# Attention scores of a six-layer decoder: from zero-padded pairs of heads to 64-row tiles, two score banks shared by self and cross attention

## The chip, the cores and the metric

The kernel runs on one core of a Trainium2 chip. The metric is device microseconds of one execution. Times below are microseconds (us) unless marked ns. PE is TensorE, DVE is VectorE, ACT is ScalarE, POOL is GpSimd.

## The reference

Four modules follow each other on `t` of shape (16, 128, 128) with a context of shape (16, 120, 64). Nearly all the time lies in the third, a decoder of six layers with 16 heads of width 64. For each layer and each batch element it computes

```python
# self attention, then cross attention, then feed-forward; each on a normalised t, each added to t
scores = einsum('bhqd,bhkd->bhqk', q, k) * D ** (-0.5)      # D = 64
scores = where(mask == 0, -1e9, scores)
attn   = softmax(scores)
o      = einsum('bhqk,bhkd->bhqd', attn, v)                 # heads side by side: 1024 wide
t      = t + o @ o_w + o_b
...
t      = t + relu(z @ w1 + b1) @ w2 + b2
```

The self scores of one head are a 128x128 product over 64 values, the cross scores a 128x120 product over 64 values.

## The kernel before

The decoder (`decoder`) is one loop over 96 units, six layers by 16 batch elements. One round `n` of the loop holds four stages of different units: queries, keys and values of unit n+1 (`qkv`), self attention of unit n (`sa`), cross attention of unit n-1 (`ca`), feed-forward of unit n-2 (`ff`). A round is the unit of time in what follows. Each engine runs its own instructions strictly in the order in which its block is written; nothing is scheduled by a planner. Semaphores join the engines: `need(...)` makes the engine wait for a count, and everything behind it on that engine waits too.

The sixteen heads of a stage go in four groups of four (`NG = 4`, `GH = 4`). A group g of self attention passes these helpers, and its cross twin passes the same ones with `ca_` in the name:

- PE `sa_scores(g)` (L999): scores into a PSUM bank. A pair of heads lies in the 128 rows of `qT[:, p, :]`, 64 rows each. Before, the keys `kT[:, p, 2, :]` hold head one in rows 0 to 63 of the first 128 columns, head two in rows 64 to 127 of the second 128 columns, and zeros elsewhere, so one matmul with 128 rows and 256 columns gives both heads. `ca_scores` (L1011) does this with 2x120 columns and three float32r products (high by high, high by low, low by high). Self scores have the bank `sc_b`, cross scores the bank `csc_b`; a new group waits until the masks of the group before have read the bank (`masked_done`, `cmasked_done`).
- DVE `mask` (L1446): adds the mask out of PSUM and takes the row minimum, one instruction a head.
- ACT `exps` (L1238): the exponentials of four heads, with their sums.
- DVE `over` (L1466): reciprocals of the sums; POOL `normalise` (L1329): the product with them.
- PE `sa_values(g)` (L1023, cross L1044): four transposes into the bank `pt_b`. It needs the group's normalised probabilities and `need(pT_ready[(g - 1) % NG], ...)`, since all groups share the one bank.
- ACT or DVE `take_pT(g)` (L1220, L1412): copies `pt_b` out and sets `pT_ready[g]`. Of self attention ACT takes groups 0, 1 and 3, DVE group 2.
- PE `sa_outputs(g)` (L1033, cross L1056): probabilities by values, two heads into the two partition halves of a bank, 64 columns of weights each; `take_oT` copies them out.

Between these stand `turn` (L959, one transpose of a normalised row block), the projections (L966, L983, L1066), `feed_up` and `feed_down` (L1081, L1089), and on DVE `add_out` (L1488, the sum with the residual), `centre` (L1435, the normalised rows), `take_ca_query` and `ca_query_low` (L1412, L1460: high and low part of the cross queries), `relu_up` (L1480).

Of the kernel before, what the change touches and what calls it, by code (L numbers as in the profile page):

```python
# [36 lines left out]
NP = H // 2  # L37
# [669 lines left out]
def decoder(nc, a, sb_, sem_, banks, t_all, ctxT, ctx_all, ident, started, ahead, l3_weights):  # L707
    with ExitStack() as ctx:
# [16 lines left out]
        keys_high, keys_low = (buf(f"keys_{k}", [128, 2, SC], F32R) for k in ("high", "low"))  # L725
        ctx_vals = buf("ctx_vals", [SC, CD])
        own_half = buf("own_half", [128, 2])

        qT, kT = buf("qT", [128, NP, S]), buf("kT", [128, NP, 2, S])
# [22 lines left out]
        class Norm:  # L752

            def __init__(self, name):
# [12 lines left out]
        halves_ready = sem("halves_ready")  # L767
        zeros_done, const_done, l3_in = sem("zeros_done"), sem("const_done"), sem("l3_loaded")
        sa_mask_set, ca_mask_set, keys_set, vals_set = (sem(k) for k in ("sa_mask_set", "ca_mask_set", "keys_set", "vals_set"))
        sc_done, masked_done, exp_done, part_done, probs_ready, pt_done, pT_ready, pv_done, oT_ready = (  # L770
            group_sems(f"sa_{k}") for k in ("scores_done", "masked_done", "exp_done", "part_done", "probs_ready",
                                            "probs_turned", "pT_ready", "pv_done", "oT_ready"))
        csc_done, cmasked_done, cexp_done, cpart_done, cprobs_ready, cpt_done, cpT_ready, cpv_done, coT_ready = (
            group_sems(f"ca_{k}") for k in ("scores_done", "masked_done", "exp_done", "part_done", "probs_ready",
                                            "probs_turned", "pT_ready", "pv_done", "oT_ready"))
        q_done, k_done, v_done, q_ready, v_ready = (
            [sem(f"sa_{k}{i}") for i in range(2)] for k in ("q_done", "k_done", "v_done", "q_ready", "v_ready"))

        k_ready = [[sem(f"sa_k_ready{i}_{half}") for half in range(2)] for i in range(2)]
        cq_done, cq_high_ready, cq_ready = (  # L780
            [sem(f"ca_{k}{i}") for i in range(2)] for k in ("q_done", "q_high_ready", "q_ready"))
# [5 lines left out]
        sc_b, csc_b, pt_b, cpt_b, pv_b, cpv_b = banks[0:6]  # L787
# [6 lines left out]
             ("key", (k_ready[0][0], k_ready[0][1]), 2),  # L794
# [7 lines left out]
             ("key", (k_ready[1][0], k_ready[1][1]), 2),  # L802
             ("value", (v_ready[1],), 2)),
        )

# [49 lines left out]
        with nc.Block() as block:  # L855
# [75 lines left out]
            def _(pe):  # L931
                pe.wait_ge(const_done, 1)

                def body(n, at):
# [5 lines left out]
                    def bank(i, name):  # L940


                        users = bank_users[i]
                        at = [u[0] for u in users].index(name)
                        if isinstance(n, int):
                            for k, (_, copied, offset) in enumerate(users):
                                for s in copied:
                                    wait(pe, s, min(n + offset - (k >= at), N))
                        else:
                            _, copied, offset = users[at - 1]  # L950
                            for s in copied:
                                need(s, offset - (at == 0))
                        return pj[i]
# [37 lines left out]
                    def sa_scores(g):  # L991

                        need(q_ready[g // 2], sa_now)
                        need(k_ready[g // 2][0], sa_now)
                        need(k_ready[g // 2][1], sa_now)
                        need(masked_done[(g - 1) % NG], sa_now if g else sa_now - 1)
# [6 lines left out]
                    def ca_scores(g):  # L1003
                        need(cq_ready[g // 2], ca_now)
                        need(keys_set, ca_now)
                        need(cmasked_done[(g - 1) % NG], ca_now if g else ca_now - 1)
                        for j in range(2):
                            p = 2 * g + j
                            parts = ((cqT_high, keys_high), (cqT_high, keys_low), (cqT_low, keys_high))
                            for i, (q, k) in enumerate(parts):  # L1010
                                last = nc.tensor.matmul(csc_b[:, j * 2 * SC:(j + 1) * 2 * SC], q[:, p, :], k[:, :, :],  # L1011
                                                        start=(i == 0), stop=(i == 2))
                        last.then_inc(csc_done[g], 1)
# [84 lines left out]
                    if run_sa:  # L1098
                        sa_scores(1)
# [3 lines left out]
                    if run_sa:  # L1103
                        sa_scores(2)
# [4 lines left out]
                    if run_ca:  # L1109
                        ca_scores(0)  # L1110
                    if run_ff:
                        feed_up()
                    if run_sa:
                        sa_scores(3)
                        sa_outputs(0)
                        sa_values(1)
                    if run_ca:
                        ca_scores(1)
# [5 lines left out]
                    if run_ca:  # L1124
                        ca_scores(2)
                    if run_qkv:
                        turn(sa, qkv_now, pt_b, pT_ready[NG - 2])
                    if run_ca:
                        ca_values(0)
# [8 lines left out]
                    if run_ca:  # L1138
                        ca_scores(3)
# [24 lines left out]
            def copies_out(need, copy):  # L1164
# [17 lines left out]
                def take_ca_query(i):  # L1182
# [3 lines left out]
                    need(csc_done[2 * i + 1], ca_now - 1)  # L1186
                    copy(cqT_high[:, 4 * i:4 * i + 4, :], pj[i][:, :].rearrange("p (c q) -> p c q", c=4)).then_inc(cq_high_ready[i], 1)

                def take_query(i):

                    need(q_done[i], qkv_now)
                    need(sc_done[2 * i + 1], qkv_now - 1)
                    copy(qT[:, 4 * i:4 * i + 4, :], pj[i][:, :].rearrange("p (c q) -> p c q", c=4), -(D ** -0.5)).then_inc(q_ready[i], 1)

                def take_key(i, half):
# [3 lines left out]
                    need(sc_done[2 * i + 1], qkv_now - 1)  # L1199
                    rows = slice(half * D, (half + 1) * D)  # L1200
# [387 lines left out]
```

## Time and profile before

| what | value |
|---|---|
| runs | 2940.33 us median of 3 (2934.49 to 2940.45) |
| profiled execution, first to last instruction | 2934.2 us (the nearest run took 2934.49) |
| mean granted TensorE clock | 0.990 |
| PE busy | 2868.0 us, 98% of the span, 22096 matmul records |
| PE weight loads busy | 2345.2 us, 80% |
| DVE / ACT / POOL busy | 69% / 72% / 45% |
| self score matmuls (L999) | 1536 records |

A float32 matmul shows as two records on PE, a float32r product as one. A record's duration contains the drain of the array, so records overlap; the step from one start to the next is what it costs in a row. In the timelines a row starts with the start and the duration; `x8` means that eight records are merged into the row, whose duration runs from the first start to the last end.

### The profile page before, as it was taken

How to read it: one execution, taken by the hardware profiler on the slowest of the kernel's cores; microseconds unless marked ns; L12 is line 12 of the kernel's file. 1: busy time of each engine (PE TensorE's matmuls, PEld its weight loads, DVE VectorE, ACT ScalarE, POOL GpSimd, SP SyncE). 2: the span in 40 equal slices, each digit the busy share in tenths (PEclk: the TensorE clock that was granted, in tenths of full speed). 3: DMA queues.
4: the chain of work that ended last, by engine and by line, in shares of the span. 5: the costliest groups of instructions: out<-in, count | busy, mean ns of one | idle time of the engine just before them, and what ended most of it. 6: DMA issues, size and time to landing. Idle time of an engine off the chain costs nothing. (4 is left out here: it accounts for less than half of the span.)

```text
span 2934.2 us, 77376 instructions
## 1 busy us (share of the span) xinstructions
PE 2868.0 (98%) x22096; PEld 2345.2 (80%) x22096; DVE 2021.9 (69%) x9789; ACT 2124.2 (72%) x8121; POOL 1326.2 (45%) x2155
## 2 busy tenths in 40 slices
PE   7699999999999999999999999999999999999997
PEld 5578888888888888888888888888888888888876
DVE  4476767767676777767677776767777676767764
ACT  2377777777777777777777777777777777777773
POOL 2344444444444444444444444444444444444441
PEclk9899999999999999999999999999999999999997
DMA  6400000100000010000000000010000010000000
GB/s 151 108 2 0 0 0 0 37 16 0 0 0 0 21 31 0 0 0 0 21 31 0 0 0 0 0 42 11 0 0 0 0 37 16 0 0 0 0 0 15
DMA packets 55345, 39.60 MB, mean 13 GB/s; under 512 B 20140, under 2 KB 49940, under 8 KB 55316
## 3 DMA queue, kind: packets, MB, share of 16 engines
q1 hardware_dynamic: 55236, 38.75, 4.7%
q10 hardware_dynamic: 80, 0.49, 0.1%
q8 instruction: 15, 0.25, 0.0%
q14 instruction: 14, 0.11, 0.0%
HBM read 31.89 MB, written 1.05 MB: 11 GB/s over the span
## 5 line engine op out<-in xcount | busy, mean ns | idle before, releaser
L1329 POOL TENSOR_TENSOR L_c_probs<-L_c_probs,L_c_part 128x480 f32<-128x480 f32 x384 | 378.9, 987 | 590.3 <-DVE L_c_part L1466 590.3
L1238 ACT ACTIVATE L_probs<-L_masked,L_least 128x128 f32<-128x128 f32 x1536 | 597.8, 390 | 58.0 <-DVE L_least L1446 49.5
L1238 ACT ACTIVATE L_c_probs<-L_c_masked,L_c_least 128x120 f32<-128x120 f32 x1536 | 583.1, 385 | 3.2 <-DVE L_c_least L1446 3.1
L1329 POOL TENSOR_TENSOR L_probs<-L_probs,L_part 128x512 f32<-128x512 f32 x384 | 399.1, 1039 | 291.7 <-DVE L_part L1466 291.7
L999 PE MATMUL bank<-L_kT,L_qT 128*128 128x256 f32 x1536 | 413.0, 391 | 3.9 <-DVE L_least L1446 3.8
L1446 DVE CUSTOM_DVE_ANT_0 L_masked<-bank,L_sa_mask_now 128x128 f32<-128x128 f32 x1536 | 352.0, 283 | 85.9 <-PE bank L999 83.5
L1446 DVE CUSTOM_DVE_ANT_0 L_c_masked<-bank,L_ca_mask_now 128x120 f32<-128x120 f32 x1536 | 337.4, 274 | 78.1 <-PE bank L1011 75.1
L1412 DVE COPY L_kT<-bank 64x512 f32<-64x512 f32 x384 | 264.5, 689 | 151.2 <-PE bank L966 145.1
L999 PEld LDWEIGHTS bank<-L_kT,L_qT 128*128 128x128 f32 x1536 | 262.1, 190 | 66.7 <-issue 39.5
L1238 ACT ACTIVATION_READ_ACCUMULATOR L_c_probs<-L_c_masked,L_c_least 128x1 f32 x1536 | 293.7, 191 | 0.0
L1238 ACT ACTIVATION_READ_ACCUMULATOR L_probs<-L_masked,L_least 128x1 f32 x1536 | 287.0, 187 | 0.0
L1220 ACT ACTIVATE L_qT<-bank 128x512 f32<-128x512 f32 x192 | 114.6, 597 | 211.3 <-PE bank L966 197.8
L1033 PE MATMUL bank<-L_pT,L_v 128*64 128x128 f32 x3072 | 252.5, 285 | 0.3 <-ACT L_oT L1220 0.3
L1044 PEld LDWEIGHTS bank<-ident,L_c_probs 128*120 128x120 f32 x1536 | 163.3, 137 | 111.5 <-issue 109.7
L1056 PE MATMUL bank<-L_c_pT,L_ctx_vals 120*64 120x256 f32 x1536 | 246.6, 399 | 3.9 <-ACT L_c_pT L1220 2.1
L1011 PE MATMUL bank<-L_keys_high,L_cqT_high 128*128 128x240 f32 x768 | 248.1, 323 | 0.9 <-DVE L_c_least L1446 0.6
L1044 PE MATMUL bank<-ident,L_c_probs 128*120 128x128 f32 x1536 | 245.8, 283 | 0.2 <-POOL L_c_probs L1329 0.2
L1023 PE MATMUL bank<-ident,L_probs 128*128 128x128 f32 x1536 | 236.4, 277 | 1.6 <-ACT L_pT L1220 1.6
L1033 PEld LDWEIGHTS bank<-L_pT,L_v 128*64 128x64 f32 x3072 | 159.8, 136 | 76.4 <-issue 64.6
L966 PE MATMUL bank<-L_sa_tnT,L_wq 128*128 128x128 f32 x1536 | 213.7, 282 | 1.3 <-DVE L_kT L1412 0.7
L1011 PE MATMUL bank<-L_keys_high,L_cqT_low 128*128 128x240 f32 x768 | 211.2, 275 | 0.0
L1011 PE MATMUL bank<-L_keys_low,L_cqT_high 128*128 128x240 f32 x768 | 211.0, 275 | 0.0
(177 smaller groups left out, 6270.1 us busy)
## 6 DMA issues: line engine op xcount, KB each, us to landing
comb_q<-in_caqT SPq DMA_DIRECT2D x6, 512.0 KB, 4.9
comb_o<-in_L_xattn_ca_ow SPq DMA_DIRECT2D x6, 512.0 KB, 5.7
L_wk<-in_sa_k SPq DMA_DIRECT2D x6, 512.0 KB, 3.2
L_wq<-in_L_xattn_sa_q SPq DMA_DIRECT2D x6, 512.0 KB, 4.3
L_wv<-in_sa_v SPq DMA_DIRECT2D x6, 512.0 KB, 5.7
L_sa_wo<-in_L_xattn_sa_ow SPq DMA_DIRECT2D x6, 512.0 KB, 3.3
L_cq<-L_cq_all SPq DMA_DIRECT2D x6, 512.0 KB, 2.9
L_co<-L_co_all SPq DMA_DIRECT2D x6, 512.0 KB, 2.9
```

What stands on the lines that cost most here:

```text
L966: last = nc.tensor.matmul(out[:, j * S:(j + 1) * S], weights[:, c * 128:(c + 1) * 128], rhs, start=True, stop=True)
L999: last = nc.tensor.matmul(sc_b[:, j * 2 * S:(j + 1) * 2 * S], qT[:, p, :], kT[:, p, :, :], start=True, stop=True)
L1011: last = nc.tensor.matmul(csc_b[:, j * 2 * SC:(j + 1) * 2 * SC], q[:, p, :], k[:, :, :], start=(i == 0), stop=(i == 2))
L1023: last = nc.tensor.transpose(pt_b[:, j * S:(j + 1) * S], probs[g % 2][:, j, :], ident[:, :])
L1033: last = nc.tensor.matmul(pv_b[half * D:(half + 1) * D, (j // 2) * S:(j // 2 + 1) * S], v[:, h * D:(h + 1) * D], pT[g % 2][:, j, :], start ...
L1044: last = nc.tensor.transpose(cpt_b[0:SC, j * S:(j + 1) * S], c_probs[g % 2][:, j, :], ident[:, :])
L1056: last = nc.tensor.matmul(cpv_b[half * D:(half + 1) * D, 0:2 * S], ctx_vals[:, :], pairs[:, :, half, :], start=True, stop=True)
L1220: need, lambda out, in_, scale=1.0: nc.scalar.activation(out, in_, ACT.Copy, scale=scale))
L1238: last = nc.scalar.activation(probs[g % 2][:, j, :], masked[g % 2][:, j, :], ACT.Exp, bias=least[:, h:h + 1], scale=-1.0, accum_out=total[ ...
L1329: nc.gpsimd.tensor_tensor(probs[g % 2][:, :, :], probs[g % 2][:, :, :], bcast(part[:, g * GH:(g + 1) * GH], [S, GH, w]), ALU.mult).then_in ...
L1412: return nc.vector.tensor_copy(out, in_)
L1446: last = nc.vector.tensor_tensor_reduce(out=masked[g % 2][:, j, :], in0=bank[:, j * w:(j + 1) * w], in1=mask[:, :], scale=1.0, scalar=3e38 ...
```

## The change

The keys lose their zero halves: `kT` is `[128, NP, S]`, `keys_high` and `keys_low` are `[128, SC]`. Each head is its own matmul on the 64 rows in which it lies, the head of rows 0 to 63 into bank `s_b[0]`, that of rows 64 to 127 into `s_b[1]`. A score block now has eight heads (four pairs, `sa_scores(0)`, `sa_scores(1)`), and the two banks serve self and cross attention in turn, sa0, sa1, ca0, ca1; each block waits until the masks of the block before have read both banks (`score_users`). The masks keep groups of four. The order of PE and DVE is rewritten around this; ACT and POOL keep theirs. `take_key` is one copy over 128 rows in place of two over 64, `set_keys` on POOL is a plain copy, and the zeroing of `kT` before the loop goes away.

```diff
-        sc_b, csc_b, pt_b, cpt_b, pv_b, cpv_b = banks[0:6]
+        s_b = banks[0:2]
+        pt_b, cpt_b, pv_b, cpv_b = banks[2:6]
...
+        score_users = (("sa0", (masked_done[1],), 1), ("sa1", (masked_done[3],), 1),
+                       ("ca0", (cmasked_done[1],), 0), ("ca1", (cmasked_done[3],), 0))
...
-                    def sa_scores(g):
...
-                        for j in range(2):
-                            p = 2 * g + j
-                            last = nc.tensor.matmul(sc_b[:, j * 2 * S:(j + 1) * 2 * S], qT[:, p, :], kT[:, p, :, :],
-                                                    start=True, stop=True)
-                        last.then_inc(sc_done[g], 1)
...
+                    def sa_scores(i):
+
+                        need(q_ready[i], sa_now)
+                        need(k_ready[i], sa_now)
+                        free(score_users, f"sa{i}")
+                        for j in range(4):
+                            p = 4 * i + j
+                            for half in range(2):
+                                rows = slice(half * D, (half + 1) * D)
+                                last = nc.tensor.matmul(s_b[half][:, j * S:(j + 1) * S], qT[rows, p, :], kT[rows, p, :],
+                                                        start=True, stop=True)
+                        last.then_inc(sc_done[i], 1)
+
+                    def ca_scores(i):
...
+                        free(score_users, f"ca{i}")
+                        parts = ((cqT_high, keys_high), (cqT_high, keys_low), (cqT_low, keys_high))
+                        for j in range(4):
+                            p = 4 * i + j
+                            for at, (q, k) in enumerate(parts):
+                                for half in range(2):
+                                    rows = slice(half * D, (half + 1) * D)
+                                    last = nc.tensor.matmul(s_b[half][:, j * SC:(j + 1) * SC], q[rows, p, :], k[rows, :],
+                                                            start=(at == 0), stop=(at == 2))
+                        last.then_inc(csc_done[i], 1)
```

PE, from the first value products of self attention on, with the line numbers of each kernel. Before (`sa_outputs(0)`, `sa_values(1)`, `ca_scores(1)`, `feed_down`, `sa_values(2)`, `sa_outputs(1)`):

```order
L1033 MATMUL bank<-L_pT,L_v 64x128 x4
L1023 MATMUL bank<-ident,L_probs 128x128 x4
L1011 MATMUL bank<-L_keys_high,L_cqT_high 128x240
L1011 MATMUL bank<-L_keys_low,L_cqT_high 128x240
L1011 MATMUL bank<-L_keys_high,L_cqT_low 128x240
L1011 MATMUL bank<-L_keys_high,L_cqT_high 128x240
L1011 MATMUL bank<-L_keys_low,L_cqT_high 128x240
L1011 MATMUL bank<-L_keys_high,L_cqT_low 128x240
L1089 MATMUL bank<-L_w,L_hid 128x128 x4
L1023 MATMUL bank<-ident,L_probs 128x128 x4
L1033 MATMUL bank<-L_pT,L_v 64x128 x4
```

Of the change the last rows of `ca_scores(0)`, which now stands here with 24 products, then the same `feed_down`, `sa_values(2)`, `sa_outputs(1)`, and `turn(sa)`:

```order
L1015 MATMUL bank<-L_keys_high,L_cqT_high 128x120 x2
L1015 MATMUL bank<-L_keys_low,L_cqT_high 128x120 x2
L1015 MATMUL bank<-L_keys_high,L_cqT_low 128x120 x2
L1093 MATMUL bank<-L_w,L_hid 128x128 x4
L1027 MATMUL bank<-ident,L_probs 128x128 x4
L1037 MATMUL bank<-L_pT,L_v 64x128 x4
L960 MATMUL bank<-ident,L_sa_z 128x128
```

The first cross scores have moved from before `feed_up` to behind `sa_values(1)`; only `feed_down` now stands between them and `sa_values(2)`, where before there were `feed_up`, `sa_scores(3)`, `sa_outputs(0)`, `sa_values(1)`, `ca_scores(1)` and `feed_down`.

ACT at the same place, from the exponentials of self group 2 on; these rows read the same in both kernels but for the line numbers (here those of before):

```order
L1238 ACTIVATE L_probs,L_total<-L_masked,L_least 128x128 x4
L1238 ACTIVATE L_c_probs,L_c_total<-L_c_masked,L_c_least 128x120 x4
L1220 ACTIVATE L_pT<-bank 128x512
L1220 ACTIVATE L_oT<-bank 128x256
L1238 ACTIVATE L_probs,L_total<-L_masked,L_least 128x128 x4
L1220 ACTIVATE L_oT<-bank 128x256
```

The second row is `ca_exps(0)`, the third `take_pT(1)`, the fifth `sa_exps(3)`. Nothing moved here.

DVE from `centre(ff)` (`L_ff_z`) on; a head's mask shows as two rows. Before:

```order
L1435 TENSOR_SCALAR L_ff_z<-t_all,L_ff_mv,L_ff_rstd 128x128
L1460 TENSOR_TENSOR L_cqT_low<-bank,L_cqT_high 128x512
L1446 ISA L_masked,L_least<-bank,L_sa_mask_now 128x128
L1446 ISA L_least 128x1
L1446 ISA L_masked,L_least<-bank,L_sa_mask_now 128x128
L1446 ISA L_least 128x1
L1446 ISA L_masked,L_least<-bank,L_sa_mask_now 128x128
L1446 ISA L_least 128x1
L1446 ISA L_masked,L_least<-bank,L_sa_mask_now 128x128
L1446 ISA L_least 128x1
L1466 RECIPROCAL L_part<-L_total 128x4
```

Of the change, up to the first head of `sa_mask_(2)`, behind which seven more heads of self masks follow, then `relu_up`, `sa_over(2)` and `ca_mask_(0)`:

```order
L1422 TENSOR_SCALAR L_ff_z<-t_all,L_ff_mv,L_ff_rstd 128x128
L1399 CAST L_cqT_high<-bank 128x512
L1448 TENSOR_TENSOR L_cqT_low<-bank,L_cqT_high 128x512 x2
L1454 RECIPROCAL L_part<-L_total 128x4
L1434 ISA L_masked,L_least<-bank,L_sa_mask_now 128x128
L1434 ISA L_least 128x1
```

The masks of self group 1 have moved from here to a place ahead of `add_out` (ca), both low parts of the cross queries now stand ahead of `over(1)`, and behind the first two cross masks DVE goes on so:

```python
                    if run_ca:
                        ca_mask_(0)
                        ca_mask_(1)
                    if run_sa:
                        sa_over(3)
                        take_pT(2, sa_now, pt_done, pt_b, S, pT, pv_done, pT_ready)
                    if run_ff:
                        add_out(ff, ff_now, (n - 2) % B, down_done, pj[1], ff_out)
                    if run_ca:
                        ca_over(0)
                        ca_mask_(2)
```

`ca_over(0)` and `ca_mask_(1)` stood ahead of `sa_over(3)` before, next to each other; now `sa_over(3)`, which needs `sa_exps(3)`, is between them.

## Rows read from the trace of the kernel before

**Rows 1.** The page's busy times, and the list of cores.

```profile
PE 2868.0 (98%) x22096; PEld 2345.2 (80%) x22096; DVE 2021.9 (69%) x9789; ACT 2124.2 (72%) x8121; POOL 1326.2 (45%) x2155
...
core 0: 2934.2 us, clock 0.990
```

**Rows 2.** Timeline of PE over one round: start, duration, what.

```profile
1518.56 1.13 PE L999 MATMUL bank<-L_kT,L_qT 128*128 128x256 f32 x4
1519.53 0.27 PE L959 MATMUL bank<-ident,L_ca_z 128*128 128x128 f32 x1
...
1525.19 0.33 PE L959 MATMUL bank<-ident,L_ff_z 128*128 128x128 f32 x1
...
1526.01 0.28 PE L1011 MATMUL bank<-L_keys_low,L_cqT_high 128*128 128x240 f32 x1
1526.12 0.27 PE L1011 MATMUL bank<-L_keys_high,L_cqT_low 128*128 128x240 f32 x1
...
1531.08 0.60 PE L1023 MATMUL bank<-ident,L_probs 128*128 128x128 f32 x4
...
1533.08 0.60 PE L1044 MATMUL bank<-ident,L_c_probs 128*120 128x128 f32 x4
...
1547.11 1.13 PE L999 MATMUL bank<-L_kT,L_qT 128*128 128x256 f32 x4
```

**Rows 3.** The same timeline: two heads side by side in column halves.

```profile
1528.42 0.66 PE L1033 MATMUL bank<-L_pT,L_v 128*64 128x128 f32 x8
```

**Rows 4.** Timeline of PE in the first module: matmuls on 64 rows, then 128.

```profile
64.93 1.03 PE L333 MATMUL bank<-L_wv,ctxT 64*120 64x128 f32 x8
65.89 0.70 PE L338 MATMUL bank<-front_xT,L_wq 128*128 128x512 f32 x1
```

**Rows 5.** Timeline of DVE in the same round.

```profile
1519.82 0.29 DVE L1446 CUSTOM_DVE_ANT_0 L_masked<-bank,L_sa_mask_now 128x128 f32<-128x128 f32 x1 [0.84 <-PE bank L999]
...
1520.67 0.64 DVE L1435 TENSOR_SCALAR L_sa_z<-t_all,L_sa_mv,L_sa_rstd 128x128 f32 x1
1521.88 0.29 DVE L1488 TENSOR_TENSOR t_all<-bank,L_ca_tb 128x128 f32 x1 [0.57 <-PE bank L1066]
...
1524.14 0.99 DVE L1435 TENSOR_SCALAR L_ff_z<-t_all,L_ff_mv,L_ff_rstd 128x128 f32 x1 [0.18 <-issue]
1525.06 0.68 DVE L1460 TENSOR_TENSOR L_cqT_low<-bank,L_cqT_high 128x512 fp32r<-128x512 f32 x1
1525.66 0.28 DVE L1446 CUSTOM_DVE_ANT_0 L_masked<-bank,L_sa_mask_now 128x128 f32<-128x128 f32 x1
...
1526.50 0.17 DVE L1466 RECIPROCAL L_part<-L_total 128x4 f32<-128x4 f32 x1
1526.59 0.65 DVE L1412 CAST L_cqT_high<-bank 128x512 fp32r<-128x512 f32 x1
1527.16 0.27 DVE L1446 CUSTOM_DVE_ANT_0 L_c_masked<-bank,L_ca_mask_now 128x120 f32<-128x120 f32 x1
...
1527.97 1.12 DVE L1480 TENSOR_SCALAR L_hid<-bank,L_b 128x128 f32<-128x128 f32 x4
...
1531.39 0.28 DVE L1488 TENSOR_TENSOR t_all<-bank,L_ff_tb 128x128 f32 x1
...
1532.32 0.17 DVE L1466 RECIPROCAL L_part<-L_total 128x4 f32<-128x4 f32 x1
```

**Rows 6.** Timeline of ACT in the same round; a row is one head of four.

```profile
1526.61 0.40 ACT L1238 ACTIVATE L_probs<-L_masked,L_least 128x128 f32<-128x128 f32 x1
...
1528.17 0.38 ACT L1238 ACTIVATE L_c_probs<-L_c_masked,L_c_least 128x120 f32<-128x120 f32 x1
...
1529.71 0.60 ACT L1220 ACTIVATE L_pT<-bank 128x512 f32<-128x512 f32 x1
...
1530.62 0.40 ACT L1238 ACTIVATE L_probs<-L_masked,L_least 128x128 f32<-128x128 f32 x1
```

**Rows 7.** Timeline of POOL in the same round.

```profile
1526.82 1.04 POOL L1329 TENSOR_TENSOR L_probs<-L_probs,L_part 128x512 f32<-128x512 f32 x1 [0.44 <-DVE L_part L1466]
```

More of the change, by code:

```diff
@@ L793, in decoder @@
              ("up", (hid_ready,), -1),
-             ("key", (k_ready[0][0], k_ready[0][1]), 2),
+             ("key", (k_ready[0],), 2),
              ("sa_project", (sa_out,), 1),
@@ L1003, in ca_scores @@
-                    def ca_scores(g):
-                        need(cq_ready[g // 2], ca_now)
-                        need(keys_set, ca_now)
[L1006 to L1013, printed above, removed]
+                    def sa_scores(i):
[9 more added lines that the diff above has]
+                        last.then_inc(sc_done[i], 1)
@@ L1103, in body @@
                     if run_sa:
-                        sa_scores(2)
+                        sa_scores(1)
                     if run_ff:
@@ L1113, in body @@
                     if run_sa:
-                        sa_scores(3)
                         sa_outputs(0)
@@ L1117, in body @@
                     if run_ca:
-                        ca_scores(1)
+                        ca_scores(0)
                     if run_ff:
@@ L1128, in body @@
                     if run_ca:
+                        ca_scores(1)
                         ca_values(0)
@@ L1338, in set_keys @@
                     def set_keys():
-                        held(csc_done[NG - 1], ca_now - 1)
-                        for keys, part in ((keys_high, ctxT), (keys_low, ctxT_low)):
-                            last = nc.gpsimd.tensor_tensor(keys[:, :, :], part[:, bass.ds((n - 1) % B, 1), :].to_broadcast([128, 2, SC]),
-                                                           bcast(own_half[:, :], [128, 2, SC]), ALU.mult)
-                        last.then_inc(keys_set, 1)
+                        held(csc_done[1], ca_now - 1)
+                        nc.gpsimd.tensor_copy(keys_high[:, :], rows_of((n - 1) % B, ctxT))
+                        nc.gpsimd.tensor_copy(keys_low[:, :], rows_of((n - 1) % B, ctxT_low)).then_inc(keys_set, 1)
                     def set_ca_mask():
@@ L1398, in _ @@
             def _(dve):
-                nc.vector.memset(own_half[:, :], 0.0).then_inc(halves_ready, 1)
-                dve.wait_ge(halves_ready, 1)
-                for half in range(2):
-                    nc.vector.memset(own_half[half * D:(half + 1) * D, half:half + 1], 1.0).then_inc(halves_ready, 1)
                 dve.wait_ge(const_done, 1)
@@ L1436, in centre, with mask @@
                                                 ALU.subtract, ALU.mult).then_inc(st.z_done, 1)
-                    def mask(g, now, done, bank, mask, mask_set, masked, least, exps, ready, w):
-                        held(done[g], now)
+                    def mask(g, now, done, mask, mask_set, masked, least, exps, ready, w):
+                        held(done[g // 2], now)
                         held(mask_set, now)
@@ L1504, in body @@
                     if run_ca:
+                        take_ca_query(1)
                         ca_query_low(0)
+                        ca_query_low(1)
                     if run_sa:
+                        sa_over(1)
                         sa_mask_(2)
-                        sa_over(1)
-                    if run_ca:
-                        take_ca_query(1)
-                        ca_mask_(0)
+                        sa_mask_(3)
                     if run_ff:
@@ L1516, in body @@
                     if run_ca:
-                        ca_query_low(1)
+                        ca_mask_(0)
+                        ca_mask_(1)
                     if run_sa:
-                        sa_mask_(3)
+                        sa_over(3)
+                        take_pT(2, sa_now, pt_done, pt_b, S, pT, pv_done, pT_ready)
+                    if run_ff:
+                        add_out(ff, ff_now, (n - 2) % B, down_done, pj[1], ff_out)
                     if run_ca:
                         ca_over(0)
-                        ca_mask_(1)
-                    if run_ff:
-                        add_out(ff, ff_now, (n - 2) % B, down_done, pj[1], ff_out)
-                    if run_sa:
-                        take_pT(2, sa_now, pt_done, pt_b, S, pT, pv_done, pT_ready)
-                        sa_over(3)
-                    if run_ca:
                         ca_mask_(2)
-                        take_pT(0, ca_now, cpt_done, cpt_b, SC, c_pT, cpv_done, cpT_ready)
                     if run_sa:
```

79 lines of the change are left out of this document (32 added, 47 removed).

## The prediction

> **What bounds the kernel now.** I read the busy times first: PE is busy for 98% of the span, at a granted clock of 0.990, and the next engine, ACT, for 72% [rows 1]. Busy is not full, so I went to the timeline of PE over one round [rows 2]: it begins with `sa_scores(0)` at 1518.56 and again at 1547.11, a round of 28.55, and the rows between follow each other almost without holes. PE sets the round; DVE, ACT and POOL wait for PE somewhere in every round and lose nothing by it. There are 96 units and 94 rounds with nearly all stages; 94 x 28.55 = 2684 of the 2934.2. That span is the base of the sum; the runs' median is 6 above it and the nearest run less than 1, so I add nothing.
>
> A kernel in which one in-order engine is just full has a second property: a wait that PE gets is not made up, since everything behind it stands. So the question is twofold: what PE's work becomes, and whether the other engines still deliver ahead of PE. Times below are counted from the first score record of a round. Before, `turn(ff)` stands at 6.63, `sa_values(2)` at 12.52 and `ca_values(0)` at 14.52 [rows 2].
>
> **PE's work.** A matmul record of 128 float32 columns on 64 rows steps by (1.03 - 0.27) / 7 = 0.109 [rows 2, 4]. 256 columns then take 0.218, four of them 0.87, and the 0.97 from the first block to `turn` [rows 2] hold 0.10 for the first weight load, which nothing hides. The trace has no two row halves at work at once. It has two column halves: eight records of 128 columns within 0.66, drain included [rows 3], where one after another they would start over 7 x 0.109 = 0.76; so halves do run together, a pair to a step. From below, a pair of row halves costs one step, 0.109; from above two, 0.218. I take one, as the column halves are the nearest row; a score block of eight heads is then 0.10 + 8 x 0.109 = 0.97, what four heads cost before. A float32r record of 240 columns steps by 0.11 [rows 2]; 120 columns could step by 0.055 if columns set it, by 0.11 if the load of 128 weight columns does. I take 0.11: the 64-row records of 128 columns show the same step. A cross block is 0.10 + 12 x 0.11 = 1.42, two of them 2.84, against 24 x 0.11 + 4 x 0.10 = 3.04 before. Self: 2 x 0.97 = 1.94 against 0.97 + 3 x 0.87 = 3.58.
>
> Changing between 64-row and 128-row shapes has a price: from the last record on 64 rows (64.93 + 7 x 0.109 = 65.69) to the next at 65.89 are 0.20 [rows 4], 0.09 more than a step. Four blocks are left (0.09 and an exposed load of 0.10 each, 0.76) and three are entered from full shapes (0.27; `sa_scores(0)` follows halves as before): 1.0. PE's own work goes to 28.55 - 3.58 - 3.04 + 1.94 + 2.84 + 1.0 = 27.7, a gain of 0.85 a round, 80 in all.
>
> The Trainium skill, TensorEngine Tiling (Array Packing), section Tiling Modes, says that tiles load weights and multiply independently and that a change of mode drains the engine; rows 3 and 4 agree on both. By its "up to 2x" for 64 rows the work of both kinds of scores would halve, which is near what I took for the self scores, while for the cross scores I keep the load as the limit.
>
> **Who delivers late.** Now the other engines, with the orders shown.
>
> First stretch, `sa_scores(0)` to `ca_scores(0)`. The first mask starts at 1.26, as before [rows 5]. Four masks take 0.84 (1525.66 to 1526.50), `centre(sa)` 0.64, the masks of group 1, now ahead of `add_out`, 0.84: `add_out` starts at 3.58, before 3.32. From it to `centre(ff)` are 2.26 (1521.88 to 1524.14, a way over POOL that no mask was holding): 5.84. Then DVE runs without a hole: `centre(ff)` 0.92, the cast 0.57, two low parts at 0.60, `over(1)` 0.09, eight masks 1.68 [rows 5]: 10.3. `ca_scores(0)` needs these masks, since it uses their banks, and follows `sa_values(1)`, whose probabilities come 0.32 + 1.04 behind `over(1)` at 8.53 [rows 5, 7], so it starts at 10.5.
>
> Second stretch, `ca_scores(0)` to `sa_values(2)`. The last pair starts at 10.5 + 0.10 + 11 x 0.11 = 11.8; 0.27 to its end and 0.13 to DVE (1518.56 + 1.13 to 1519.82) [rows 2, 5]: `ca_mask_(0)` at 12.2. It takes 0.81 (1527.16 to 1527.97). ACT starts `ca_exps(0)` at 13.1 and needs 1.54 (1528.17 to 1529.71) [rows 6]. Only then, at 14.6, comes `take_pT(1)`, 0.60, because ACT's order was left as it was. `sa_values(2)` waits for that copy: 15.3 with a hand-over of 0.06 (1524.14 + 0.99 to 1525.19) [rows 2, 5]. PE had only `feed_down` (8 x 0.11) in between and is there at 13.0; it stands for 2.3. Before, the round was at 12.52 here.
>
> Third stretch, to `ca_values(0)`. ACT goes on to `sa_exps(3)` 0.91 behind the start of `take_pT(1)` (1529.71 to 1530.62), at 15.55, and ends it 1.56 later (1526.61 to 1528.17) [rows 6], at 17.1. `sa_over(3)` on DVE waits for this, and behind it are queued `take_pT(2)` and `add_out(ff)`, 0.93 together (1531.39 to 1532.32) [rows 5], then `ca_over(0)` at 18.2. POOL adds 0.32 and 1.04 [rows 5, 7]: `ca_values(0)` starts at 19.6. PE is there at 18.3 (15.3 + 2.0 as before - 0.66 + 1.42 + 0.2) and stands 1.3 more. The lag is 5.1.
>
> From `ca_values(0)` to the end of the round PE needed 14.03; one cross block of 6 x 0.11 is gone from it: 13.4. The round is 33.0. Smaller hand-overs in this tail, which I have not followed, can only add; I take 33.1, 4.55 more than before. 94 x 4.55 = 428, so 2934 + 428 = **3362, say 3360**.
>
> The rest costs nothing: the two key copies, the keys on POOL and the zeroing ahead of the loop become cheaper, but DVE and POOL there work behind PE's tail, which covers them; without that cover they would save less than 1 a round, on an engine that does not set it.
>
> **Rivals.**
> Loads in turn: if the two 64-row weight loads of a pair follow each other, a pair costs two steps. `sa_scores(0)` ends 8 x 0.109 = 0.87 later and `ca_scores(0)` 12 x 0.11 = 1.32, both on the chain; the other two blocks fall into PE's waits. Round 35.3, 94 x 6.75 = 634: 3570. For it: the step of 0.109 is the same for 128 columns of float32 and 240 of float32r, so a load may well be the limit [rows 2, 4]. Against it: rows 3, though with loads of 64 columns each. The Trainium skill, TensorE: Matmul & The Clock Gate, section LDWEIGHTS, prices a load by its columns and not by its rows; by that, two half-height loads cost twice one full load unless they run together. Rows 3 do not settle it, as there the columns are halved too.
>
> Shorter waits: cross pairs at 0.055 (0.6 off the chain), or DVE faster in its long run, as without POOL's work beside it: `centre(sa)` and `centre(ff)` are the same instruction and took 0.64 and 0.99 [rows 5]. With 0.7 to 2 off, rounds of 31.1 to 32.4: 3170 to 3300.
>
> No delay at all, the other side: PE keeps its pace and the kernel gains its 0.85 a round, 2855. It needs the lag at `ca_values(0)` to be under 0.66, the block that is gone behind it, not 5.1: the cross exponentials of group 0 would have to be done 4.4 earlier, with `ca_scores(0)` at 6. For it: before, ACT and DVE had slack, 72% and 69% [rows 1]. Against it: `ca_scores(0)` waits by the code for masks that DVE ends at 10.3, and the slack of an engine does not shorten a chain through four.
>
> A lower clock: PE would be at work for 27.7 of 33.1, not nearly all the time. Were the granted clock at its lower level for a tenth of that work, it would add up to 2.8 a round: 3620. The trace of before has no such round.
>
> **Numbers.** Chances: the forecast 0.66, loads in turn 0.14, shorter waits 0.11, no delay 0.05, lower clock 0.04. Hand-overs that I put at 0.06 to 0.13 are some ten; a mistake of 0.1 in each moves the time by 94. The range of 3250 to 3590 holds the forecast with that, the loads in turn, and the slower part of the shorter waits: 0.8. Faster by over 0.2% (about what a measurement here can tell from no change) has 0.04, within it 0.01, slower 0.95.
>
> **What would show it.** In the trace after: pairs of score records that start within 0.01 of each other, steps of 0.11; PE idle ahead of `sa_values(2)` for about 2.3 a round, released by ACT's copy `L_pT`; PE idle ahead of `ca_values(0)` for about 1.3, released by POOL; DVE idle at `sa_over(3)`, released by ACT; PE's busy share down to 85%. Wrong it would be if the rows showed PE at `sa_values(2)` without a wait, or steps of 0.2 in the score blocks.

## Result and profile after

The changed kernel takes 3713.11 us, median of 4 runs (3709.54 to 3714.06), beside 2940.38 for the kernel before, measured alongside (4 runs): a ratio of 1.2638, 95% interval [1.2619, 1.2657]. It is slower, as forecast, but by 773 us and not by 420; the time lies above the range.

The list of cores, the busy times and the row of the granted clock over 40 slices, after, to be read against [rows 1]:

```profile
core 0: 3712.3 us, clock 0.869
...
PE 3217.2 (87%) x25936; PEld 2601.1 (70%) x25936; DVE 1856.0 (50%) x9594; ACT 2094.5 (56%) x8121; POOL 1262.7 (34%) x2154
...
PEclk9788888888888889898888888898988888988887
```

PE has less to do by the plan and is busy for 349 us more. That is the first sign that not all of the loss is waiting: the mean clock is 0.869 instead of 0.990. The clock has two levels, 2.4 and 1.2 GHz, so 2 x (1 - 0.869) x 3712 = 973 us of the span were at the lower one, against 59 before.

The timeline of PE over one round after (start, duration, what; in brackets the idle time ahead and what ended it), to be read against [rows 2]:

```profile
1507.34 1.16 PE L1001 MATMUL bank<-L_kT,L_qT 64*128 64x128 f32 x16
1508.43 0.33 PE L960 MATMUL bank<-ident,L_ca_z 128*128 128x128 f32 x1
...
1514.06 0.33 PE L960 MATMUL bank<-ident,L_ff_z 128*128 128x128 f32 x1 [0.62 <-DVE L_ff_z L1422]
...
1515.34 1.13 PE L1085 MATMUL bank<-L_ff_tnT,L_w 128*128 128x128 f32 x8 [0.52 <-DVE L_cqT_low L1448]
...
1517.71 0.32 PE L1015 MATMUL bank<-L_keys_high,L_cqT_high 64*128 64x120 f32 x2
...
1522.58 0.63 PE L1027 MATMUL bank<-ident,L_probs 128*128 128x128 f32 x4 [2.23 <-ACT L_pT L1215]
...
1525.19 0.45 PE L960 MATMUL bank<-ident,L_sa_z 128*128 128x128 f32 x1 [1.22 <-DVE L_pT L1399]
...
1530.41 2.08 PE L967 MATMUL bank<-L_sa_tnT,L_wq 128*128 128x128 f32 x8
...
1539.77 1.06 PE L967 MATMUL bank<-L_sa_tnT,L_wq 128*128 128x128 f32 x8
...
1544.22 1.05 PE L1001 MATMUL bank<-L_kT,L_qT 64*128 64x128 f32 x14
```

The round is 1544.22 - 1507.34 = 36.88, before 28.55; 94 x 8.33 = 783, and the spans differ by 778, so this round holds the whole loss. Two waits stand out, 2.23 ahead of `sa_values(2)` and 1.22 ahead of `turn(sa)`, with two small ones, 0.62 and 0.52. The last two projections (L967) tell the other half: eight records by `wq` take 2.08 behind the waits and eight of the same shape 1.06 at the end of the round.

The same round cut at these places (length, then busy time of PE, PE's loads, DVE, ACT and POOL, with the number of records of each, then the granted clock; the last two columns are DMA):

```profile
1507.34:1522.58 15.24, 11.81 (x124) 10.40 (x123) 10.39 (x64) 9.66 (x40) 6.80 (x14) 1.00 0.00 0
1522.58:1524.20 1.62, 1.39 (x12) 0.82 (x12) 0.00 (x0) 1.62 (x10) 0.00 (x0) 0.78 0.00 0
1524.20:1534.40 10.20, 9.21 (x57) 8.12 (x57) 3.06 (x15) 3.90 (x16) 3.21 (x4) 0.53 0.00 0
1534.40:1544.22 9.82, 9.82 (x74) 6.80 (x73) 5.08 (x20) 6.16 (x22) 2.77 (x4) 1.00 0.00 0
```

The clock is full until PE has stood the 2.23, falls just behind it, stays at about half for 10 us and is full again for the tail. Every round does this: between 300 and 3300 us of the span the clock falls in 82 of 82 rounds, for 7 to 10 us each time.

### The profile page after: what moved, and what is told of

It reads as the page before. It is cut to its first block and busy times, and to the rows that moved or that the text cites. A ratio compares the mean times of both kernels' runs of the same rounds, so it can differ in the third digit from the quotient of the medians.

```text
span 3712.3 us, 84110 instructions
## 1 busy us (share of the span) xinstructions
PE 3217.2 (87%) x25936; PEld 2601.1 (70%) x25936; DVE 1856.0 (50%) x9594; ACT 2094.5 (56%) x8121; POOL 1262.7 (34%) x2154
## 5 line engine op out<-in xcount | busy, mean ns | idle before, releaser
L1027 PE MATMUL bank<-ident,L_probs 128*128 128x128 f32 x1536 | 279.6, 312 | 219.6 <-ACT L_pT L1215 212.7
L1027 PEld LDWEIGHTS bank<-ident,L_probs 128*128 128x128 f32 x1536 | 205.0, 161 | 259.1 <-issue 228.6
L1037 PE MATMUL bank<-L_pT,L_v 128*64 128x128 f32 x3072 | 313.7, 336 | 2.1 <-ACT L_pT L1215 2.1
L1048 PE MATMUL bank<-ident,L_c_probs 128*120 128x128 f32 x1536 | 295.5, 323 | 2.0 <-POOL L_c_probs L1323 2.0
L967 PE MATMUL bank<-L_sa_tnT,L_wq 128*128 128x128 f32 x1536 | 289.7, 348 | 0.6 <-ACT L_sa_tnT L1224 0.6
L967 PEld LDWEIGHTS bank<-L_sa_tnT,L_wq 128*128 128x128 f32 x1536 | 255.9, 253 | 32.3 <-issue 31.4
L1015 PE MATMUL bank<-L_keys_high,L_cqT_high 64*128 64x120 f32 x1536 | 273.5, 353 | 1.3 <-DVE L_c_least L1434 0.9
L1399 DVE COPY L_kT<-bank 128x512 f32<-128x512 f32 x192 | 132.8, 692 | 264.1 <-PE bank L967 253.1
L1015 PE MATMUL bank<-L_keys_low,L_cqT_high 64*128 64x120 f32 x1536 | 264.0, 341 | 0.0
L1015 PE MATMUL bank<-L_keys_high,L_cqT_low 64*128 64x120 f32 x1536 | 263.6, 341 | 0.0
```

The lines of the kernel that those rows point to most:

```text
L967: last = nc.tensor.matmul(out[:, j * S:(j + 1) * S], weights[:, c * 128:(c + 1) * 128], rhs, start=True, stop=True)
L1015: last = nc.tensor.matmul(s_b[half][:, j * SC:(j + 1) * SC], q[rows, p, :], k[rows, :], start=(at == 0), stop=(at == 2))
L1027: last = nc.tensor.transpose(pt_b[:, j * S:(j + 1) * S], probs[g % 2][:, j, :], ident[:, :])
L1037: last = nc.tensor.matmul(pv_b[half * D:(half + 1) * D, (j // 2) * S:(j // 2 + 1) * S], v[:, h * D:(h + 1) * D], pT[g % 2][:, j, :], start ...
L1048: last = nc.tensor.transpose(cpt_b[0:SC, j * S:(j + 1) * S], c_probs[g % 2][:, j, :], ident[:, :])
L1399: return nc.vector.tensor_copy(out, in_)
```

## Experiments

Theory: the loss is late delivery (the chain of the prediction), and its holes in PE's work lower the clock; the order alone does both, the 64-row tiles neither. Rivals: the tiles themselves lower the clock, or the clock has nothing to do with the holes, or the deliveries would be late in any order because DVE and ACT are too slow. Each ratio below is to the kernel before, measured alongside: 2937.69 us (7 runs) for `e1_fill`, `e2_act_order`, `e3_padded` and `e4_padded_act`, 2939.52 (23) for `e5_orders` and `e6_self_tiles`, 2940.05 (13) for `e8_stats_first`, `e9_fill_first` and `e10_fill_second`.

**e1_fill: the holes filled, nothing else.**

```diff
+                    def fill(count):
+                        for _ in range(count):
+                            nc.tensor.matmul(cpt_b[:, 0:128], ident[:, :], ident[:, :], start=True, stop=True)
...
+                        fill(9)
...
                         sa_values(2)
                         sa_outputs(1)
...
+                        fill(5)
...
                         turn(sa, qkv_now, pt_b, pT_ready[NG - 2])
```

> The changed kernel with 14 products of the identity by itself written to a free bank, nine ahead of sa_values(2) and five ahead of turn(sa), where PE stood idle; no order and no wait is changed. Theory: the chain of waits alone would make a round of 33.1 us, and the other 3.8 us of the measured 36.88 are PE at its lower clock, which falls because PE stands idle. Then the granted clock is at least 0.97, ca_values(0) starts at about 19.7 us of the round, a round takes 33.1 to 33.6 and the kernel 3360 to 3410 us. Rival: the clock falls because 64-row products use half of the array's rows; the filling does not help, the clock stays near 0.87 and the time at 3710 us or above.

Measured 3388.98 us, ratio 1.1539 [1.1520, 1.1558], clock 0.990 over a span of 3385.7. PE's timeline over one round:

```profile
1516.43 1.16 PE L1001 MATMUL bank<-L_kT,L_qT 64*128 64x128 f32 x16
...
1529.28 2.17 PE L1098 MATMUL bank<-ident 128*128 128x128 f32 x18
1531.67 0.63 PE L1027 MATMUL bank<-ident,L_probs 128*128 128x128 f32 x4 [0.22 <-ACT L_pT L1223]
...
1532.82 1.38 PE L1098 MATMUL bank<-ident 128*128 128x128 f32 x10
...
1536.00 0.65 PE L1048 MATMUL bank<-ident,L_c_probs 128*120 128x128 f32 x4
...
1549.67 1.16 PE L1001 MATMUL bank<-L_kT,L_qT 64*128 64x128 f32 x16
```

`sa_values(2)` still comes 15.24 behind the start of the round: nothing is delivered earlier. Yet the round falls from 36.88 to 33.24, since PE stays at its upper level. So 327 of the 778 us of span are the clock, and the clock falls because of the holes; the other 451 are the waits, less what PE's own work gained.

**e9_fill_first and e10_fill_second: which hole does it.** The same edit, with `fill(9)` alone, and with `fill(5)` alone.

> The changed kernel with nine products of the identity with itself, into a bank that is free there, on TensorE ahead of sa_values(2) alone: they take nothing's place, since TensorE stands 2.23 us there, and their output is not read. The hole of 1.22 us ahead of turn(sa) stays. Theory (the longer of the two holes lowers the clock): clock 0.96 or more and 3390 to 3450 us, as with both holes filled (3389). Rival (either hole is enough to lower it): clock below 0.93 and 3550 to 3720.

> The changed kernel with five such products ahead of turn(sa) alone; the hole of 2.23 us ahead of sa_values(2) stays. Theory (the longer hole lowers the clock): clock 0.90 or less and 3600 to 3720 us, near the changed kernel's 3713. Rival (it takes both holes together, and either filled gives the clock back): clock 0.96 or more and 3390 to 3450.

Measured 3570.11 us, ratio 1.2148 [1.2126, 1.2170], clock 0.929 for the first, and 3694.83 us, 1.2569 [1.2546, 1.2591], clock 0.883 for the second. What I put down as the theory, that the longer hole decides, falls with the first: the hole at `turn(sa)` is enough by itself. Its row and the windows around it:

```profile
1531.02 0.30 PE L960 MATMUL bank<-ident,L_sa_z 128*128 128x128 f32 x1 [1.40 <-DVE L_pT L1405]
...
1531.00:1532.50 1.50, 1.48 (x23) 1.38 (x25) 0.16 (x2) 1.14 (x6) 1.20 (x2) 1.00 0.00 0
1532.50:1534.50 2.00, 2.00 (x16) 1.55 (x16) 0.90 (x8) 0.83 (x5) 1.02 (x2) 0.53 0.00 0
1534.50:1536.50 2.00, 2.00 (x15) 1.67 (x12) 1.11 (x3) 0.00 (x0) 0.25 (x1) 0.62 0.00 0
1536.50:1538.50 2.00, 2.00 (x23) 1.84 (x23) 0.56 (x1) 1.89 (x7) 0.74 (x1) 1.00 0.00 0
```

PE stood 1.40, went on for 1.5 at full clock, and then, in this round, worked at half for under 4. In the second kernel the hole of 2.23 is followed by more than 12 at half in the round shown, although PE was kept at work from then on:

```profile
1511.50:1514.00 2.50, 0.27 (x3) 0.19 (x2) 0.88 (x10) 2.40 (x11) 0.00 (x0) 0.83 0.00 0
1514.00:1518.00 4.00, 4.00 (x22) 3.34 (x22) 1.05 (x4) 1.89 (x9) 1.26 (x2) 0.50 0.00 0
1518.00:1522.00 4.00, 4.00 (x30) 3.56 (x30) 0.47 (x5) 1.97 (x9) 0.95 (x2) 0.50 0.00 0
1522.00:1526.00 4.00, 4.00 (x22) 3.33 (x22) 1.54 (x9) 0.49 (x1) 0.99 (x1) 0.50 0.00 0
```

So either hole lowers the clock, the longer one for longer. But neither does it every time, and one round isn't like the next: between 300 and 3300 us of the span the clock falls in 70 of 85 rounds of the first kernel, for 3 to 7 us, and in 59 of 82 of the second, for 10 to 14, though the hole is there in each. Filling the first hole alone gives back 143 us (3713 - 3570), filling the second alone 18, filling both 324. The Trainium skill, TensorE: Matmul & The Clock Gate, section HAM oscillation — how this bites in real kernels, tells of a kernel whose clock falls anew behind each wait for a transfer. The same happens here behind waits for other engines, and 1.40 us are enough in most rounds.

**e2_act_order: one line of ACT's order.**

```diff
                         sa_exps(2)
-                    if run_ca:
-                        ca_exps(0)
                     if run_sa:
                         take_pT(1, sa_now, pt_done, pt_b, S, pT, pv_done, pT_ready)
                         take_oT(0, sa_now, pv_done, pv_b, oT, o_done, oT_ready)
                         sa_exps(3)
+                    if run_ca:
+                        ca_exps(0)
```

> The changed kernel with one edit on ACT: ca_exps(0) moves from ahead of take_pT(1) to behind sa_exps(3). Theory: the wait at sa_values(2) goes (under 0.2 us), sa_over(3) on DVE no longer waits, ca_values(0) starts at about 16.5 us of the round, the clock stays up (0.97 or more), a round takes 29.9 and the kernel 3060 us (3000 to 3130). Rival one: the lower clock comes from the 64-row products; then it stays near 0.87 and the kernel takes 3300 or more. Rival two: the wait only moves to ca_values(0), which waits for the later ca_exps(0); then 3300 or more with the clock still low.

Measured 3076.69 us, ratio 1.0479 [1.0457, 1.0501], clock 0.989. All of PE's waits in a round, and the rows that end it:

```profile
1502.18 1.16 PE L1001 MATMUL bank<-L_kT,L_qT 64*128 64x128 f32 x16
...
1508.90 0.33 PE L960 MATMUL bank<-ident,L_ff_z 128*128 128x128 f32 x1 [0.61 <-DVE L_ff_z L1423]
...
1510.19 1.13 PE L1085 MATMUL bank<-L_ff_tnT,L_w 128*128 128x128 f32 x8 [0.52 <-DVE L_cqT_low L1449]
...
1515.04 0.60 PE L1027 MATMUL bank<-ident,L_probs 128*128 128x128 f32 x4
...
1516.77 0.30 PE L960 MATMUL bank<-ident,L_sa_z 128*128 128x128 f32 x1 [0.55 <-DVE L_pT L1400]
...
1532.15 1.05 PE L1001 MATMUL bank<-L_kT,L_qT 64*128 64x128 f32 x14
```

The four cross exponentials ahead of the copy `take_pT(1)` were the long wait: `sa_values(2)` stands at 12.86 without one, and 636 of the 773 us are back. The three waits left add up to 1.68, and they do not lower the clock.

**e3_padded and e4_padded_act: the order without the tiles.** The new order, blocks and shared banks, but keys with zeros and products on 128 rows, as before (the cut shows the self scores; the cross scores change likewise); then the same with ACT's order of `e2_act_order`.

```diff
-                            for half in range(2):
-                                rows = slice(half * D, (half + 1) * D)
-                                last = nc.tensor.matmul(s_b[half][:, j * S:(j + 1) * S], qT[rows, p, :], kT[rows, p, :],
-                                                        start=True, stop=True)
+                            last = nc.tensor.matmul(s_b[j // 2][:, j % 2 * 2 * S:(j % 2 + 1) * 2 * S], qT[:, p, :], kT[:, p, :, :],
+                                                    start=True, stop=True)
```

> The new orders, the eight-head blocks and the two shared banks with the zero-padded keys and full 128-row products of before: the order alone. Theory: the waits of ACT and DVE come from the order, so they are all there; sa_scores(0) takes 1.84 in place of 0.97 us, a round is 37 to 38 us, the clock falls as in the changed kernel, 3770 us (3680 to 3860). Rival: the 64-row products bring the clock down; without them the clock is 0.97 or more and the time 3400 to 3460 us.

> Padded keys as in e3_padded and the ACT order of e2_act_order together. Theory: round of about 30.7 us at the full clock, 3135 us (3060 to 3210), so that the 64-row tiles are worth some 75 us against e2_act_order once the long waits are gone. Rival: the tiles are worth their work on PE alone, 1.6 us a round less 1.0 for the changes of shape, some 55 us or less; or nothing.

Measured 3635.33 us, ratio 1.2374 [1.2354, 1.2395], clock 0.919, and 3140.91 us, 1.0702 [1.0681, 1.0723], clock 0.989. The first waits where the changed kernel does:

```profile
1532.33 0.63 PE L1027 MATMUL bank<-ident,L_probs 128*128 128x128 f32 x4 [2.42 <-ACT L_pT L1216]
...
1534.94 0.45 PE L963 MATMUL bank<-ident,L_sa_z 128*128 128x128 f32 x1 [1.40 <-DVE L_pT L1408]
```

No 64-row tile is in it, and the clock falls all the same, while `e1_fill` has the tiles and keeps 0.990, so the rival of the tiles is out. It came out under my range, and faster than with the tiles: at 0.919 it spent 2 x 0.081 x 3634 = 589 us at the lower level and not 973. Why the stretch is shorter there I cannot say from these runs. At full clock, where the clock is no part of it, the tiles with their plainer key copies are worth 3140.91 - 3076.69 = 64 us, between the 75 of the theory and the 55 of its rival.

**e5_orders: the other deliveries.** On top of `e2_act_order`, moves on four engines:

```diff
 PE
+                        sa_values(0)
                         turn(ff, ff_now, cpv_b, coT_ready[NG - 1])
-                        sa_values(0)
+                        sa_outputs(0)
                         feed_up()
-                        sa_outputs(0)
                         sa_values(1)
...
-                        turn(sa, qkv_now, pt_b, pT_ready[NG - 2])
                         ca_scores(1)
-                        ca_values(0)
+                        turn(sa, qkv_now, pt_b, pT_ready[NG - 2])
                         sa_outputs(2)
+                        ca_values(0)
 ACT: take_pT(0) ahead of affine(ff)
 POOL: sa_norm(0) ahead of rstd(ff)
 DVE
-                        centre(ff, ff_now, (n - 2) % B)
-                        take_ca_query(1)
                         ca_query_low(0)
-                        ca_query_low(1)
+                        centre(ff, ff_now, (n - 2) % B)
                         sa_over(1)
                         sa_mask_(2)
+                        take_ca_query(1)
                         sa_mask_(3)
+                        ca_query_low(1)
-                        relu_up()
                         sa_over(2)
+                        relu_up()
```

> The changed kernel with cross probabilities behind the self ones on ACT (as in the run before this one) and with its other late deliveries re-ordered: on GpSimd the first self normalisation ahead of the feed-forward rstd, on TensorE sa_values(0) ahead of turn(ff), sa_outputs(0) ahead of feed_up, turn(sa) behind ca_scores(1) and ca_values(0) behind sa_outputs(2); on VectorE ca_query_low(0) in the hole ahead of centre(ff), sa_mask_(2) and (3) ahead of ca_query_low(1). Theory (what is left of the loss is late delivery alone): TensorE's three waits of that run, 0.61 + 0.52 + 0.55 us a round, go but for some 0.4, the round falls from 29.97 to about 28.7, and the time to 3077 - 1.27 x 94 = 2957 us (2925 to 3000), clock 0.98 or more. Rival (each delivery is late again at the next place, since VectorE and ACT set the round together): a round of 29.5 or more, 3030 to 3080.

Measured 2942.20 us over 12 runs, ratio 1.0013 [1.0001, 1.0024]: the new tiles, at the pace of the kernel before. Of PE's waits one is left:

```profile
1502.52 0.66 PE L1037 MATMUL bank<-L_pT,L_v 128*64 128x128 f32 x8
...
1525.50 0.33 PE L960 MATMUL bank<-ident,L_ff_z 128*128 128x128 f32 x1 [0.49 <-DVE L_ff_z L1424]
...
1531.07 0.66 PE L1037 MATMUL bank<-L_pT,L_v 128*64 128x128 f32 x8
```

The round is 28.55, to the hundredth that of before, and 28.06 of it are PE's work with waits too short to be printed. The rival, that the deliveries are late wherever one puts them, falls: DVE and ACT could keep pace with these tiles in another order.

**e6_self_tiles: cross scores back on padded keys.** On top of `e5_orders`; GpSimd again writes the keys with their zeros.

```diff
-                                for half in range(2):
-                                    rows = slice(half * D, (half + 1) * D)
-                                    last = nc.tensor.matmul(s_b[half][:, j * SC:(j + 1) * SC], q[rows, p, :], k[rows, :],
-                                                            start=(at == 0), stop=(at == 2))
+                                last = nc.tensor.matmul(s_b[j // 2][:, j % 2 * 2 * SC:(j % 2 + 1) * 2 * SC], q[:, p, :], k[:, :, :],
+                                                        start=(at == 0), stop=(at == 2))
```

> The kernel of e5_orders with the cross scores back on zero-padded keys (128 rows, 240 columns, 12 products a block of eight heads instead of 12 pairs) and the self scores alone on 64-row tiles. Theory (a cross pair costs 0.11 us as a padded cross product does, and each block of pairs pays for two changes of tile shape): 2 blocks save some 0.2 us each, 0.4 x 94 = 38 us under e5_orders, about 2920 (2885 to 2965). Rival (the cross tiles bring something, or the wider key writes on GpSimd delay the first normalisation): the same time as e5_orders or more.

Measured 2935.27 us over 12 runs, ratio 0.9981 [0.9969, 0.9994]. That beats the kernel before, by 0.2%, and every other kernel here, but it is 7 us under `e5_orders` and not 38. One cross block in PE's timeline, first with tiles (`e5_orders`):

```profile
1527.94 0.32 PE L1015 MATMUL bank<-L_keys_high,L_cqT_high 64*128 64x120 f32 x2
...
1529.54 1.16 PE L1093 MATMUL bank<-L_w,L_hid 128*128 128x128 f32 x8
```

and then padded (`e6_self_tiles`):

```profile
1528.49 0.35 PE L1015 MATMUL bank<-L_keys_high,L_cqT_high 128*128 128x240 f32 x1
...
1530.10 1.16 PE L1093 MATMUL bank<-L_w,L_hid 128*128 128x128 f32 x8
```

1.60 and 1.61. This block can't tell what the tiles cost, since in both kernels `feed_down` (L1093) waits here for DVE's `relu_up`, whose four records are, in `e5_orders`,

```profile
1528.40 1.09 DVE L1470 TENSOR_SCALAR L_hid<-bank,L_b 128x128 f32<-128x128 f32 x4
```

and in `e6_self_tiles`

```profile
1528.96 1.09 DVE L1477 TENSOR_SCALAR L_hid<-bank,L_b 128x128 f32<-128x128 f32 x4
```

They end at 1529.49 and 1530.05, and `feed_down` starts 0.05 later each time. The other cross block, ahead of `turn(sa)`, shows a price: from its first product to the end of the turn's step it takes 1504.84 - 1503.10 = 1.74 with tiles and 1505.39 - 1503.73 = 1.66 padded. 94 x 0.08 = 7.5, against the 7 us measured. So the tiles gain nothing for the cross scores, as the theory had it; of their changes of shape, put at 0.2 a block, the wait hides one and the other costs 0.08.

**e8_stats_first: the last wait.** On top of `e6_self_tiles`, `add_out(ca)`, `stats(ff)` and `sa_over(0)` ahead of `sa_mask_(1)` on DVE, and `rstd(ff)` back ahead of `sa_norm(0)` on POOL.

> The kernel of e6_self_tiles with two more moves for its last wait, 0.50 us a round at turn(ff): on VectorE the sum of the cross output and the feed-forward statistics go ahead of sa_mask_(1), on GpSimd the feed-forward rstd goes ahead of the first self normalisation. Theory: rstd starts some 0.9 us earlier, the centred input is done by the end of sa_values(0), and of the wait 0.2 to 0.4 us goes, since sa_scores(1) now stands for sa_mask_(1), some 0.2: 2935 - 0.2 x 94 = about 2916 us (2895 to 2935). Rival (sa_mask_(1) 0.7 us later delays sa_exps(1) and with it what ACT does next): 2935 or more.

Measured 2950.92 us over 8 runs, ratio 1.0040 [1.0025, 1.0055]. The rival holds: the wait at `turn(ff)` is gone, and two others stand in its place.

```profile
1501.01 0.66 PE L1037 MATMUL bank<-L_pT,L_v 128*64 128x128 f32 x8 [0.58 <-ACT L_pT L1217]
...
1527.17 1.16 PE L1003 MATMUL bank<-L_kT,L_qT 64*128 64x128 f32 x16 [0.52 <-DVE L_least L1444]
```

## Why the prediction was right and wrong

Right in sign and mechanism; wrong in size, by one step.

**The step that failed** is that PE's work would run at full clock in a round with holes. The text had it as the rival "a lower clock", at 0.04, with the argument that the trace of before has no such round. Its rounds could not show one, since PE has no hole in them, so they were no evidence on what a hole does. The first modules of the same trace were, and I did not look there:

```profile
96.89 2.08 PE L481 MATMUL bank<-comb_k,comb_q 128*128 128x128 f32 x8 [3.00 <-ACT L_cq_all L497]
...
100.11 1.06 PE L481 MATMUL bank<-comb_k,comb_q 128*128 128x128 f32 x8
```

Behind this hole of 3.00 the granted clock is 0.50 (96.3 to 99.7), and eight records take 2.08 that take 1.06 a little later; behind one of 2.66, which ends at 87.31, it stayed full. So the price, up to 2.8 a round, should have carried far more weight. Measured, it is 36.88 - 33.24 = 3.64 a round, 327 us of span. Without it the forecast would have stood: `e1_fill`, which is the changed kernel at full clock, has a round of 33.24 (forecast 33.1) and 3389 us (forecast 3360, range 3250 to 3590).

**The chain** held nearly stage by stage. `ca_scores(0)` was put at 10.5 and came at 10.37; `sa_values(2)` at 15.3, came at 15.24 behind a wait of 2.23 for ACT's `L_pT` (forecast 2.3). The waits of 0.62 at `turn(ff)` and 0.52 at `feed_up` ahead of them were not foreseen; they cost nothing as long as DVE's masks, which end at 1517.54, hold `ca_scores(0)` to 1517.71. DVE's rows show the next stretch, `sa_over(3)` waiting for ACT, with the copy and the sum queued behind it as described:

```profile
1524.28 0.18 DVE L1454 RECIPROCAL L_part<-L_total 128x4 f32<-128x4 f32 x1 [3.16 <-ACT L_probs L1233]
1524.37 0.68 DVE L1399 COPY L_pT<-bank 128x512 f32<-128x512 f32 x1
1524.96 0.28 DVE L1476 TENSOR_TENSOR t_all<-bank,L_ff_tb 128x128 f32 x1
```

**The second wait was put in the wrong place.** I had PE standing 1.3 at `ca_values(0)` for POOL. It stands 1.22 at `turn(sa)`, two blocks earlier, for DVE's copy `take_pT(2)` in the queue above: `turn(sa)` needs `pT_ready[NG - 2]` of the round, which I read past. At full clock the cost is the same, as `ca_scores(1)` then follows the wait instead of preceding it: in `e1_fill` `ca_values(0)` comes 1536.00 - 1516.43 = 19.57 into the round, forecast 19.6, and does not wait. That the two agree is partly luck: POOL's product, from which the 19.6 came, ends at 1535.55 there, 19.12 into the round, and PE comes later because of the other wait.

**The tiles** step as taken: sixteen records of self products within 1.16, the two of a pair less than 0.01 apart, so 0.11 a pair, and a block of 1.09 up to the next instruction, where 0.97 and 0.09 were put down; cross pairs at 0.11. Loads of two halves do run together, so the rival of loads in turn is out. **PE's own work** was under-priced: 28.06 (`e5_orders`, other orders) against 27.7, a gain of 0.49 a round in place of 0.85. The term of 1.0 a round for changes of shape was not too small where it can be read: it holds 0.09 + 0.10 + 0.09 = 0.28 for the first cross block, and the rows give 0.19. From the start of `sa_values(1)` to that of `sa_values(2)`, with that block and `feed_down` between, `e2_act_order` takes 1515.04 - 1511.97 = 3.07 and `e4_padded_act`, the same order with padded products, 1514.12 - 1511.24 = 2.88. Some of the 0.36 is short waits, as the one at `feed_down` in `e5_orders`; the 28.55 of before holds such waits too (`turn(ff)` starts 0.06 behind DVE's `L_ff_z` [rows 2, 5]), so neither figure is work alone. The rest is not settled.

**No delay**, the rival on the other side, needed another order and not faster engines: two sets of moves make the lag vanish, and then the 0.49 gained pays for the one wait of 0.49 that is left.

## What to carry to other kernels

Before regrouping the work of an engine that is just full, follow each delivery to it in the queue of every other in-order engine: here four exponentials ahead of one copy on ACT, left where they stood, cost 312 us at full clock (3389 against 3077) and 636 with what the clock added. Where a forecast puts holes like these into TensorE's work in every round (1.40 and 2.23 us each lowered the clock alone), price a stretch at half clock behind them; filling a hole with idle products shows in one run how much of a loss that is. A 64-row tile pays where the padded product takes two steps for a pair (self scores), and not where it takes one already (cross scores).

## What was not expected of the hardware

One hole of 1.40 us a round (`e9_fill_first`) was followed by a stretch of 3 to 7 us at 1.2 GHz in 70 of 85 rounds, one of 2.23 (`e10_fill_second`) by one of 10 to 14 us in 59 of 82; in the rounds shown TensorE was fully at work in it. Holes of 0.52 to 0.61, three of them in a round of 29.97 (`e2_act_order`), left the clock at 2.4 GHz.

Leaving a block of 64-row products costs a tenth of a microsecond, and a wait at the same place hides it. Where nothing else holds `feed_down`, it starts 0.20 behind the last product of the tiled cross block (1513.84 and 1514.04 in `e2_act_order`) and 0.11, which is one step, behind that of the padded one (1513.11 and 1513.22 in `e4_padded_act`). Where it waits for `relu_up`, it is 0.34 and 0.29 (`e5_orders`, `e6_self_tiles`).

`centre(ff)` and `centre(sa)` are one instruction, and DVE took 1.00 for the one and 0.34 for the other. POOL's row of `e2_act_order`:

```profile
1507.72 1.04 POOL L1324 TENSOR_TENSOR L_probs<-L_probs,L_part 128x512 f32<-128x512 f32 x1
```

and DVE's:

```profile
1507.85 1.00 DVE L1423 TENSOR_SCALAR L_ff_z<-t_all,L_ff_mv,L_ff_rstd 128x128 f32 x1 [1.14 <-POOL L_ff_rstd L1312]
```

The DVE instruction ends 0.09 behind POOL's (1508.85 and 1508.76); with the normalisation put ahead of `rstd(ff)` it took 0.41 (`e5_orders`). The Trainium skill, SBUF — State Buffer, section SBUF: two separate sides, says that the port pair which these two engines share is held for a whole instruction and the other one stands; the trace agrees, as far as one instruction a round shows it.
